# A decoder layer on eight cores: eight small products issued in two groups of four

**Profiler page.** One profiled execution on the slowest core, in us unless ns is written; L12 is line 12 of the kernel. 1 busy time (PEld: TensorE's weight loads), 2 busy tenths in 40 slices (PEclk: granted clock), 3 DMA queues, 4 the chain that ended last, 5 costly groups with the idle time before them and its releaser, 6 DMA issues. The chain is left out here.

```text
span 209.3 us, 3383 instructions; the slowest of 8 cores (206.0 to 209.3 us)
## 1 busy us (share of the span) xinstructions
PE 191.9 (92%) x1233; PEld 127.1 (61%) x1233; DVE 150.6 (72%) x272; ACT 108.5 (52%) x193; POOL 104.6 (50%) x86
## 2 busy tenths in 40 slices
PE   7389979999999899999999999998899899987994
PEld 7256758755554546546475445586886444466993
DVE  1568859687989998979979868387967886026324
ACT  2238895886978565585345354441315376850020
POOL 7314547549676786665967664908030970001000
PEclk9758998899999999999999999969999999999999
DMA  5991453715136663763743000000000000000000
GB/s 106 214 231 34 109 131 69 189 41 128 21 91 193 173 143 113 196 158 87 179 114 102 1 3 2 3 0 3 0 0 3 0 0 3 0 3 0 3 2 13
DMA packets 10813, 14.97 MB, mean 72 GB/s; under 512 B 4171, under 2 KB 5323, under 8 KB 10764
## 3 DMA queue, kind: packets, MB, share of 16 engines
q1 hardware_dynamic: 10796, 14.75, 29.1%
HBM read 8.36 MB, written 0.07 MB: 40 GB/s over the span
## 5 line engine op out<-in xcount | busy, mean ns | idle before, releaser
L1214 ACT ACTIVATE probs<-bank 128x512 f32<-128x512 f32 x64 | 37.5, 600 | 28.4 <-PE bank L575 27.7
L934 DVE TENSOR_REDUCE mneg<-bank 128x1 fp32r<-128x512 f32 x64 | 42.2, 673 | 11.2 <-PE bank L543 10.7
L1329 POOL TENSOR_TENSOR psums<-psums,probs 128x512 f32<-128x512 f32 x32 | 45.0, 1405 | 8.9 <-ACT probs L1214 7.0
L543 PE MATMUL bank<-khaux,qaux 96*128 96x512 f32 x64 | 28.9, 460 | 2.5 <-DVE mneg L934 1.1
L582 PE MATMUL bank<-probs,vst 128*64 128x512 f32 x128 | 30.8, 604 | 0.0
L574 PE MATMUL bank<-qaux,khaux 97*128 97x512 f32 x64 | 29.1, 455 | 0.8 <-ACT probs L1214 0.8
L636 PE MATMUL bank<-onesb 128*128 128x128 bf16 x360 | 26.1, 234 | 1.1 <-DVE onesb L844 1.1
L1329 POOL TENSOR_TENSOR psums<-probs 128x512 f32<-128x512 f32 x16 | 20.4, 1274 | 12.8 <-ACT probs L1214 12.8
L575 PE MATMUL bank<-qfull,klohi 128*128 128x512 f32 x64 | 26.0, 406 | 0.0
L636 PEld LDWEIGHTS bank<-onesb 128*128 128x128 bf16 x360 | 24.0, 107 | 2.8 <-issue 1.3
L543 PEld LDWEIGHTS bank<-khaux,qaux 96*128 96x128 f32 x64 | 19.6, 310 | 9.3 <-DVE mneg L934 4.6
(11 more groups left out here) (194 smaller groups left out, 309.4 us busy)
## 6 DMA issues: line engine op xcount, KB each, us to landing
qfull<-qhi SPq DMA_DIRECT2D x16, 128.0 KB, 2.4
qfull<-qlo SPq DMA_DIRECT2D x16, 128.0 KB, 2.4
warena<-in_w SPq DMA_DIRECT2D x4, 512.0 KB, 3.7
w2s<-in_w SPq DMA_DIRECT2D x4, 512.0 KB, 4.5
qaux<-qhi SPq DMA_DIRECT2D x15, 128.0 KB, 2.3
cossin<-in_cos_sin SPq DMA_DIRECT2D x1, 512.0 KB, 8.1
warena<-in_rest_w SPq DMA_DIRECT2D x1, 512.0 KB, 10.3
prepw<-in_prep_w SPq DMA_DIRECT2D x1, 512.0 KB, 12.1
```

The costliest lines, as they stand in the source:

```text
L543: nc.tensor.matmul(MAXB[t % 2][:], qaux[0:MROW, u].rearrange("k (q t) -> k t q", t=QT)[:, t], khaux[0:MROW, g], start=True, stop=True).the ...
L934: nc.vector.tensor_reduce(mneg[:, n % 2, t:t + 1], MAXB[t % 2][:], AX.X, ALU.max, negate=True).then_inc(a_mx, 1)
L1214: nc.scalar.activation(probs[:, n % 4, t], STB[t % 2][:], ACT.Exp, scale=HD ** -0.5).then_inc(a_exp, 1)
L1329: ins = nc.gpsimd.tensor_tensor(sums, probs[:, n % 4, 0] if t == 1 else sums, probs[:, n % 4, t], ALU.add)
```

**Starting point.**

- time, median of 3 runs: 210.21 us (209.01 to 211.19)
- time of the profiled execution: 211.16 us
- its span, slowest core (core 7): 209.3 us
- spans of the other cores: 206.0 to 206.9 us
- TensorE busy (core 7): 191.9 us, 92%
- VectorE, ScalarE, GpSimd busy: 150.6, 108.5, 104.6 us
- mean granted TensorE clock, core 7: 0.958

**Task.**

```python
# x (2, 512, 128), ctx_768 (2, 32, 96), float32
x = x + self_attention(layernorm(x))   # 16 heads of 64, 4 key heads, rotary positions, linear bias
# cross-attention, 8 heads of 64, 32 context rows
q = (layernorm(x) @ W_q).reshape(b, n, 8, 64)
k = (ctx_768 @ W_k).reshape(b, j, 8, 64)
v = (ctx_768 @ W_v).reshape(b, j, 8, 64)
attn = softmax(masked(einsum('bihd,bjhd->bhij', q, k) / 8))
x = x + einsum('bhij,bjhd->bihd', attn, v).reshape(b, n, 512) @ W_o + b_o
x = x + ffn(layernorm(x))              # 16-head attention, then 8 experts of which one is taken
```

**Modification.**

`("half", 0)` is a new step that only TensorE takes: the four key products, ahead of tile 0 of head 1. `("prep", 0)` is now the four value products, ahead of tile 1, and signals VectorE, which makes all of its copies then. `("prep", 1)` moves from ahead of tile 3 of head 1 to ahead of tile 0 of head 2. The constant `WEIGHTS_AT` is renamed, and the large loads become steps of the list, at the place where they were issued before.

```diff
-    put(1, 0, ("hi", 3), ("prep", 0))
-    put(1, 1, ("lo", 3))
-    put(1, 3, ("prep", 1))
+    put(1, 0, ("hi", 3), ("half", 0))
+    put(1, 1, ("lo", 3), ("prep", 0))
+    put(2, 0, ("prep", 1))
...
                 if taken % QT == QT - 1:
                     plan.append(("m", taken // QT))
+                    if LARGE_AT <= taken // QT < LARGE_AT + 9:
+                        plan.append(("large", taken // QT - LARGE_AT))
...
-                if part == 0:
+                if part < 2:
                     pe.wait_ge(s_prep, N_PREP)
-                    for n, w in enumerate((wkx, wvx)):
-                        for h in range(XP):
-                            at = (n * XP + h) * S2
-                            ins = nc.tensor.matmul(mb[:, at:at + S2], w[:, h * P:(h + 1) * P], ctxT, start=True, stop=True)
+                    w = (wkx, wvx)[part]
+                    for h in range(XP):
+                        at = (part * XP + h) * S2
+                        ins = nc.tensor.matmul(mb[:, at:at + S2], w[:, h * P:(h + 1) * P], ctxT, start=True, stop=True)
...
-                if kind == "prep":
-                    prep(e[1], take(e)).then_inc(a_misc[turn(e)[0]], 1)
+                if kind == "half":
+                    prep(0, take(("prep", 0)))
+                elif kind == "prep":
+                    prep(e[1] + 1, MISC[turn(e)[0]] if e[1] == 0 else take(e)).then_inc(a_misc[turn(e)[0]], 1)
```

More of the change, by code:

```diff
@@ L81 @@
 LATER_AT = 6
-WEIGHTS_AT = 5
+LARGE_AT = 5
 def attention_plan():
@@ L452, in _ @@
                     maximum_row(e[1])
-                    if WEIGHTS_AT <= e[1] < WEIGHTS_AT + 9:
-                        large_piece(e[1] - WEIGHTS_AT)
+                elif e[0] == "large":
+                    large_piece(e[1])
                 elif e in (("st", G - 1, QT - 1), ("st", 2 * G - 1, QT - 1)):
```

**Forecast.** The prediction took TensorE, at its granted clock, to carry the pace where the change acts, the gain being bounded by the cores. Sum: 210.2 - 1.2 + 0.2 = 209.2 us, range 207.8 to 210.8.

**Outcome.** Run time went up by 0.93%.

The change made the kernel slower: 211.37 us (median of 14 runs, 210.81 to 213.11) against 209.64 us for the kernel before (median of 14 runs beside it). The ratio is 1.0093, with a 95% interval of 1.0071 to 1.0115. Ratios leave disturbed runs out, medians don't, and where too few runs are left no ratio is given.

A forecast was written before the change was run, and what follows sets the result against it.

The forecast's parts named there:

- a score tile between the bursts: Head 1's start: a score tile between two bursts of some 0.95 us makes TensorE look less idle; most cores lose the clock fall.
- the whole gain of 1.2 us: Slowest core, without slack: removing one clock fall near head 1's start was perhaps worth 1.2 us.
- The cost of 0 to 0.2 us: VectorE's block copies and ScalarE's key and value copies move one tile later, the latter before a 0.93 us wait.
- The premise that TensorE carries the pace there: Where the change acts, TensorE issues score tiles back to back and its clock decides how long each takes.
- The bound of 0.8 us per fall: Core 4 without a fall ends at 206.0 us, core 0 at 206.8: one fall costs at most about 0.8 us there.
- The strongest way to slower: Fall shifts to the second preparation's small passes beside head 2's projection; delayed ScalarE copies hold up score tiles: 211.0 us.
- The reading that a slow pass comes about 1.3 us after the small products end: Slowest core, before head 1: a 512-column pass then takes 0.63 us against 0.39 later, so the clock fell to 1.2 GHz.

**Why the prediction was wrong.**

The main cause of the slowdown is where four of the eight small products stand in TensorE's order. TensorE takes its steps in the order of the list, and the row-maximum product that follows the first tile of head 1 waits for VectorE's reduction: it starts 7.7 to 8.2 us after head 0's first score product on every core profiled, whether sixteen, eight or no passes of the small products stand ahead of it. The kernel before issued all eight ahead of that wait; the change issues four behind it. With the change as it is, except that those four are issued just ahead of that row-maximum product, the kernel took 209.83 us, 1.0024 of the kernel before (0.9979 to 1.0068), against 211.37 us and 1.0093 for the change.

The place costs in two ways. On cores at full clock the four products land on TensorE's path, and head 3's first score product starts 21.3 to 21.5 us after head 0's, against 20.7 to 20.8 us with the four ahead of the wait. The kernel before had 21.1 us, because its second preparation, `("prep", 1)`, stands earlier: moved alone to where the change has it, it lets head 3 start at 20.6 to 20.8 us. On cores where the clock drops to 1.2 GHz near 33 us it costs more, and these decide the time, which is that of the slowest core: on core 5 of the change, at a mean clock of 0.81 between 30 and 48 us, head 3 starts at 23.87 us, against 21.90 us on a core with a fall before. In the profiled executions no core went below 0.91 in that stretch with all eight products ahead of the wait (three kernels); with some or all behind it, the lowest were 0.81 (the change, and the change with its first group issued twice), 0.72 (all eight behind it) and 0.62 (the split with the second preparation where it was). The spans of all runs say the same: 208.5 us or more was the span of 11 of 256 cores of the kernel before, 46 of 112 with the change, 6 of 88 with the four issued ahead of the wait, and 31 of 32 with all eight behind it.

Point by point:

- The claim that a score tile between the bursts makes TensorE look less idle, so that the clock stops falling on most cores: this step failed, and the whole gain of 1.2 us with it. The clock fell on 4 of 8 cores before and on 4 of 8 with the change, and on one of them for longer. Between 31 and 34 us TensorE was busy for 2.94 of 3 us on a core with a fall before, so it fell there almost without idle time, and for 2.22 us on the slowest core now: the split made it idle more, not less. Nor does a long fall need that idle time: with the first four products issued twice the wait was filled, TensorE was busy for 2.95 of these 3 us on one core, and its clock still fell, to a mean of 0.81 over 30 to 48 us, as on the slowest core of the change.
- The cost of 0 to 0.2 us: it was worked out from VectorE's and ScalarE's copies alone. The term that was left out is TensorE's own: four products, 0.97 us together, behind a wait rather than in it. On cores at full clock the next tile came 0.7 to 0.9 us later.
- The premise that TensorE carries the pace there, with score tiles back to back: not where the small products stand. With the first four issued twice, 0.9 us of added work, tile 1 of head 1 started 10.4 to 10.5 us after head 0's first score product, against 10.2 to 10.4: ahead of the wait they cost next to nothing.
- The bound of 0.8 us per fall, and 1.2 us on the slowest core: roughly right in the kernel before, where a fall delayed head 3 by 0.4 to 0.9 us, but the slowest core there lost only 0.7 us by it. That core was last because head 0's first score product started at 26.32 us on it, against 23.6 to 24.7 us on the others, which the change doesn't touch. And 0.8 us is no bound for the change. A fall of about the same depth (0.91 over 30 to 48 us) lets head 3 start at 21.5 to 22.0 us before and at 22.8 us with the change.
- The strongest way to slower that was named, the later second preparation: it isn't one. Moved alone, it left the time at 0.9996 of before (0.9951 to 1.0042), and head 3 came 0.3 us earlier on cores at full clock. Nor did the fall shift there: on the slowest core now the clock is 0.50 between 34 and 38 us, and the second preparation starts at 40.56 us. That the time given for this way, 211.0 us, lies near the measured 211.37 us is luck.
- The reading that a slow pass comes about 1.3 us after the small products end: they end at 33.67 us (31.80 + 1.87) and the pass shown starts at 35.15, which is 1.5 us. The sum doesn't rest on it.

The Trainium skill, on its page "TensorE: Matmul & The Clock Gate", section "A second HAM failure mode: psum-queue depth-cycling" (HAM is the page's name for what sets that clock), tells of a kernel whose TensorE clock swings because the engine idles briefly and often between groups of products. This trace agrees in that a wait of 0.74 us, followed by 32-column products, stood ahead of the longest fall of the change; but with that wait filled by more such products 4 of 8 cores still fell, one of them to 0.81, so a fall here doesn't need that wait.

What stays open: why a fall lasts longer when the small products follow the row-maximum product. The runs show that it does, that it goes away when they are issued ahead, and that filling the wait doesn't shorten it; what it is in the order of narrow and wide products that lengthens it, they don't show. Each profile is one execution, with eight cores.

**What to carry to other kernels.**

Before moving work out of a stretch, look at what the engine does next there: work that stands ahead of a wait for another engine is nearly free up to the length of the wait, and the same work behind it isn't. In an engine that takes its steps in order, "one tile later" may mean "on the other side of a wait"; find the instruction that waits, and place side work ahead of it. Where the time is that of the slowest of eight cores, read the cores one by one: on those at full clock this change delayed head 3 by 0.2 to 0.5 us, on the slowest by about 2 us against a core with a fall before.

**What was not expected of the hardware.**

Whether four products of 32 columns stand ahead of one row-maximum product or behind it changed how long TensorE ran at 1.2 GHz. Over 30 to 48 us the mean granted clock was 1.00 on 6 of 8 cores, and 0.91 on the others, with the four ahead; with them behind it was below 1.00 on 4 of 8, down to 0.81, and with all eight behind on all eight, down to 0.72. The clock also fell where TensorE hardly idled: 0.70 between 31 and 34 us on a core of the kernel before that was busy for 2.94 of these 3 us. Cores that run the same program in the same execution differ, too: with the split alone, core 2 ran at 0.62 in that stretch and ended at 212.1 us, core 4 at 1.00 and ended at 206.5 us.
